# Two-layer feature-interaction tower on one core: the block-diagonal factor of the phi matmuls is built on VectorE in place of GpSimd, and the table gathers are spread over 20 turns a chunk

## The chip, the cores and the metric

One core of one Trainium2 chip. The metric is the device time of one execution in microseconds (us); the median over runs is compared. Engine names in the profile: PE is TensorE (PEld its weight loads), DVE is VectorE, ACT is ScalarE, POOL is GpSimd, SP is SyncE, whose queue issues most DMAs (SPq).

## The reference, cut to what matters

A batch of 512 rows, each with 40 embeddings of 32 numbers gathered from 40 tables. Two interaction layers follow, then a small dense network. In each layer, for every row b and embedding position k:

```python
phi   = einsum('bfk,bgk->bkfg', x0 * wk, xi * wq)      # 40 x 40, then 40 x 200 per (b, k)
alpha = softmax(phi, axis=2)                           # over f, the 40 original fields
x     = alpha * transpose(x0 * wv)[:, :, :, None]
out   = einsum('bkc,cj->bjk', x.reshape(B, K, -1), cw) # 200 outputs; layer 1 takes layer 0's
z     = concat(out0, out1).sum(k)                      # then 416 -> 512 -> 256 -> 1
```

## The kernel before, in words

The batch is worked in 128 quads of 4 rows. A quad puts 4 x 32 (row, k) pairs on the 128 partitions. The work is a software pipeline written out by hand: every engine runs its own `turn(t, ...)` for t from -5 to 129, and in turn t it does different stages of different quads. Engines meet only through counting semaphores, and each engine takes its instructions in the order in which they are written; a wait holds back all that stands behind it on that engine.

The stages of one quad q, with the turn in which each is done:

- Turn q-4, GpSimd: `make_abc` scales the row data loaded as `er`, and `make_phi0` writes the 40 x 40 products into `x0` (two buffers). VectorE subtracts a guard from it (`ends0`, `low`, `guard0`, `shift0`).
- Turn q-3: ScalarE takes the exponential (`exp_0`), VectorE sums and inverts (`sum_0`, `rec_0`), and GpSimd's last work of the turn is `scale_x0` (lines 397 to 404): two products over 128 x 1600 numbers, by `rec0` (line 400) and by the third part of `abc` (line 403). The second one signals `x0_made`.
- Turn q-2: TensorE's turn begins with `turn_x0` (line 733), which waits for `x0_made` and transposes `x0` in 13 pieces (line 739). ScalarE copies them out, `out0_of` (line 803) contracts them with the first layer's weights in two groups, and VectorE's `make_c` (line 504, multiply on line 508) makes layer 1's right factor from the result. Also in turn q-2, GpSimd's `make_as` (line 376) makes `a_s`, the left factor of layer 1, from the row data `ea`; `max_a` (line 510) on VectorE takes its maximum over the fields.
- Turn q-1, GpSimd: `make_w` (lines 362 to 374) subtracts that maximum (`a_m`, line 366) and multiplies by a mask into the block-diagonal `wphi` (line 372; two buffers), the weights of the phi matmuls.
- Turn q: TensorE's `phi_of` (line 774) makes phi in five rounds of 8 fields, with ScalarE's `exp_1` (line 618) behind each. GpSimd makes `vsel` (line 382) and adds two of the five rounds into `pair` (`add_pair`, line 391), so that `sums_of` (line 755) has four rounds of sums in place of five; the round that reads `pair` (r = 1) stands near the end of TensorE's turn, behind phi round 4.
- Turn q+1: the last round of sums (r = 4), the reciprocal `rec_1` (VectorE, line 486), its spread over partitions by TensorE (`spread_rec`, line 817) in two halves, four products `norm` on VectorE (line 498), two behind each half, and the contraction `xsum_of` (line 827).

`a_s` and `a_max` have one buffer each. `make_as` of quad q+1 waits for `am_made` of quad q before it overwrites `a_s`.

TensorE's order in turn t: `z0_of`(t+1), `turn_x0`(t+2), a step of the second contraction where there is one (turns 34 to 129), sums round 4 of t-1, phi 0 of t, first half of `spread_rec`(t-1), phi 1, first group of `out0_of`(t+2), phi 2, second group, second half of `spread_rec`, phi 3, sums 2, xsum 0 and 1 of t-1, phi 4, sums 3, sums 1 (the one that reads `pair`), xsum 2 and 3.

GpSimd's order in turn t: `make_abc`(t+4), `make_phi0`(t+4), `make_w`(t+1), `make_as`(t+2), `make_vsel`(t), `add_pair`(t), gathers, `scale_x0`(t+3). VectorE's order in turn t: `rec_1`(t-1), `norm` 0 and 1 of t-1, `sum_0` and `rec_0` of t+3, `ends0`(t+4), `max_a`(t+2), `norm` 2 and 3, `make_c`(t+2), `low`, `guard0`, `shift0`.

The rows come in four chunks of 32 quads. While the quads of one chunk are worked, GpSimd gathers the next chunk's embeddings by indirect DMAs (`fetch_some`, line 415, 40 for a chunk); `LOOPS` (line 51) says in which turns. Before the change these are turns 2 to 49, 5 gathers in two turns; behind each 16 such turns stands a `prepare` in which TensorE transposes the new embeddings.

The SP queue's turn t has: load of `er` (waits `abc_made`), load of `ea` (waits `as_made`), loads of the step, the doubling of `c` through DRAM and back as `u` (line 250), the spill of xsum.

Of the kernel before, what the change touches and what calls it, by code (L numbers as in the profile page):

```python
# [5 lines left out]
ALU = mybir.AluOpType  # L6
# [5 lines left out]
P = 128  # L12
B, F, K, G = 512, 40, 32, 200
NB = P // K
QUADS = B // NB
KH, KL = 2, 16
# [11 lines left out]
H = G // 2  # L28
XB, XW = 32, F * G // 32
NDENSE, N1, N2 = 16, 512, 256  # L30
FETCH = 5
LAG = 34
RING = 12

def counts(n):

    return not isinstance(n, int) or n > 0


def live(t):  # L40

    return not isinstance(t, int) or 0 <= t < QUADS


def step_of(t):
# [2 lines left out]

LOOPS = [(2, 18, 1, None), (18, 34, 2, None), (34, 50, 3, 0), (50, 66, None, 0), (66, 98, None, 1),
         (98, 124, None, 2)]


def run_turns(engine, turn, prepare, unrolled=False):
# [18 lines left out]
def cin_tower(nc, ids, tables, dense, wa, wq1, wd, cw0, cw1, w1, b1, w2, b2, w3, consts, x_scratch, out):  # L74
    with ExitStack() as ctx:
        def sb(name, shape, dt=F32):
            return ctx.enter_context(nc.sbuf_tensor(name, shape, dt))
# [20 lines left out]
        mask = sb("mask", [P, KL])  # L98
# [17 lines left out]
        abc = sb("abc", [P, 2, 3, F])  # L116
        a_s = sb("a_s", [P, KH * F])
        a_max = sb("a_max", [P, KH])
        a_m = sb("a_m", [P, KH * F])
        ends = sb("ends", [P, 2])  # L120
        wphi = sb("wphi", [P, 2, KH * F * KL])
        vsel = sb("vsel", [P, 2, NB * (KH * Q * K + 1)])
# [39 lines left out]
        pR = psum("pR", [P, 2, 512])  # L162
        pS, pX = pSX[:, 0:G], pSX[:, G:G + XW]
        pZ1 = pO[:, 256:256 + G]
        m0 = pR[:, 0, 2 * G:2 * G + F]
        low0 = pR[:, 0, 2 * G + F:2 * G + 2 * F]

        names = """loaded_idx cw0_turned cw1_turned loaded loaded_top fetched zeroed const_step
            ekf_kept e2_kept rows_stored e_turned e_kept er_loaded ea_loaded abc_made as_made amax_made am_made w_made
# [6 lines left out]
        s = {n: sem(n) for n in names.split()}  # L176
# [14 lines left out]
        def _(sp):  # L191
# [97 lines left out]
            def loop(first, last, chunk):  # L289
                with sp.Fori((first - 1) // 2, (last - 1) // 2 + 1) as m:  # L290
                    turn(m * 2 + 1, 1, chunk)
                    turn(m * 2 + 2, 0, chunk)
# [2 lines left out]
            for t in range(-5, 1):  # L295
                turn(t, t % 2)
            turn_cw1()
            loop(1, 18, None)
            store_rows(1)
            loop(19, 32, None)  # L300
            sp.wait_ge(s["spilled"], 16 * 32)
            sp.wait_ge(s["cw1_turned"], 16 * 14)
            loop(33, 34, 0)
            store_rows(2)
            loop(35, 50, 0)
            store_rows(3)
            loop(51, 64, 0)
            sp.wait_ge(s["spilled"], 16 * 64)
            loop(65, 96, 1)
            sp.wait_ge(s["spilled"], 16 * 96)  # L310
            loop(97, 122, 2)
            for t in range(123, QUADS):
# [29 lines left out]
        def _(pool):  # L342
# [16 lines left out]
                pool.tensor_tensor(abc[:, u, 1:3, :], er[:].unsqueeze(1).to_broadcast([P, 2, F]),  # L359
                                   w_row[:, 2:4, :], ALU.mult).then_inc(s["abc_made"], 1)  # L360

            def make_w(t, u):
                pool.wait_ge(s["amax_made"], t + 1)
                if counts(t):
                    pool.wait_ge(s["w_made"], t)
                pool.tensor_tensor(a_m[:].rearrange("p (h f) -> p h f", h=KH), a_s[:].rearrange("p (h f) -> p h f", h=KH),
                                   a_max[:].unsqueeze(2).to_broadcast([P, KH, F]),
                                   ALU.subtract).then_inc(s["am_made"], 1)
                if counts(5 * (t - 1)):
                    pool.wait_ge(s["phi_made"], t * 5 - 5)  # L370
                pool.wait_ge(s["am_made"], t + 1)
                pool.tensor_tensor(wphi[:, u, :].rearrange("p (f k) -> p f k", k=KL),  # L372
                                   a_m[:].unsqueeze(2).to_broadcast([P, KH * F, KL]),
                                   mask[:].unsqueeze(1).to_broadcast([P, KH * F, KL]), ALU.mult).then_inc(s["w_made"], 1)

            def make_as(t):
                pool.wait_ge(s["ea_loaded"], t * 16 + 16)
                if counts(t):
                    pool.wait_ge(s["am_made"], t)
                pool.tensor_tensor(a_s[:], ea[:], ws[:].rearrange("p h f -> p (h f)"), ALU.mult).then_inc(s["as_made"], 1)  # L380

            def make_vsel(t, u):
# [32 lines left out]
            def fetch_some(t, u, chunk, i):  # L415

                done = EKF1 * (chunk - 1) + i
                if u == 0 and done:
                    pool.wait_ge(s["ekf_kept"], EKF0 + done)
                    pool.wait_ge(s["e2_kept"], EKF0 + done)  # L420
                for f in range(3) if u == 0 else range(3, FETCH):
                    fetch(chunk, i * FETCH + f, stage[:, f, :], s["fetched"])

            def turn(t, u, fetched, chunk):
                if live(t + 4):
                    make_abc(t + 4, u)
                    make_phi0(t + 4, u)
                if live(t + 1):
                    make_w(t + 1, 1 - u)
                if live(t + 2):  # L430
                    make_as(t + 2)
                if live(t):
                    make_vsel(t, u)
                    add_pair(t, u)
                if fetched is not None:
                    fetch_some(t, u, *fetched)
                if live(t + 3):
                    scale_x0(t + 3, 1 - u)
# [9 lines left out]
        def _(dve):  # L448
# [3 lines left out]
            k = s["const_step"]  # L452
# [51 lines left out]
            def make_c(t):  # L504
                dve.wait_ge(s["out0_made"], t + 1)
                if counts(t):
                    dve.wait_ge(s["c_stored"], t * 32)
                dve.tensor_tensor(c1[:], pO[:, 0:G], wq1_row[:], ALU.mult).then_inc(s["c_made"], 1)

            def max_a(t):  # L510
                dve.wait_ge(s["as_made"], t + 1)
                if counts(t):
                    dve.wait_ge(s["am_made"], t)
                dve.tensor_reduce(a_max[:], a_s[:].rearrange("p (h f) -> p h f", h=KH), AX_X, ALU.max
                                  ).then_inc(s["amax_made"], 1)

            def ends0(t, u):
                dve.wait_ge(s["abc_made"], t + 1)
# [25 lines left out]
            def turn(t, u, fetched, chunk):  # L544
                step = chunk is not None and step_of(t)
                if live(t - 1):
                    rec_1(t - 1)
                if step:
                    add_z1(t, chunk)
                if live(t - 1):  # L550
                    norm(t - 1, 1 - u, 0)
                    norm(t - 1, 1 - u, 1)
                if live(t + 3):
                    sum_0(t + 3, 1 - u)
                    rec_0(t + 3)
                if live(t + 4):
                    ends0(t + 4, u)
                if live(t + 2):
                    max_a(t + 2)
                if live(t - 1):  # L560
                    norm(t - 1, 1 - u, 2)
                    norm(t - 1, 1 - u, 3)
                if live(t + 2):
                    make_c(t + 2)
                if live(t + 4):
                    low(t + 4, u)
                    guard0(t + 4, u)
                    shift0(t + 4, u)
# [145 lines left out]
        def _(pe):  # L714
# [187 lines left out]
                              skip_group_check=True)  # L902

            def prepare(c):
                pe.wait_ge(s["exp_made"], 5 * (18 + 16 * (c - 1)))
                turn_e(c)
                pe.wait_ge(s["e_kept"], c + 1)

# [123 lines left out]
```

## Time and profile before

| What | Value |
|---|---|
| Median of 3 runs | 2956.62 us (2954.44 to 2968.44) |
| Profiled execution, own time | 2966.72 us |
| Profiled execution, span of its instructions | 2964.9 us |
| PE busy | 2726.2 us, 92% |
| POOL busy | 2354.0 us, 79% |
| DVE busy | 1984.3 us, 67% |
| ACT busy | 1593.7 us, 54% |
| Chain that ended last | PE 54%, POOL 27%, issue 8%, ACT 6% |

The span runs from the first to the last instruction of one execution. Busy times are sums over the instructions of an engine, and a wait is put down to what came last before the instruction could begin. PEclk or "granted clock" is TensorE's clock as a share of 2.4 GHz; it has two levels, 1.2 GHz (0.5) and 2.4 GHz (1.0), and a value between them is a mix over a stretch.

### The profile page before, as it was taken

To read this page: it belongs to the slowest core of one execution; us is meant where nothing else is said; L and a number is where in the kernel's file an instruction comes from. 1 tells how busy PE (TensorE), PEld (TensorE's weight loads), DVE (VectorE), ACT (ScalarE), POOL (GpSimd) and SP (SyncE) were. 2 spreads that over 40 slices of the span, in tenths; PEclk is the share of its full clock that TensorE was granted. 3 is DMA by queue.
4 is the path that set the end of the run, shared out by engine and by line. 5 is a ranking of instruction groups with operands and counts; after the bars stand their busy time and mean duration, and the time that the engine had idled before them with its cause. 6 is when DMAs were issued, how large, how long until landed. Compare 5 with 4: busy or idle time off the path is not lost.

```text
span 2964.9 us, 104003 instructions
## 1 busy us (share of the span) xinstructions
PE 2726.2 (92%) x43272; PEld 2169.7 (73%) x43272; DVE 1984.3 (67%) x1919; ACT 1593.7 (54%) x1977; POOL 2354.0 (79%) x1444
## 2 busy tenths in 40 slices
PE   0779898899899999999999999999999999999977
PEld 0667777777777777777777777777777877777745
DVE  1356676676667676677777777777777777777630
ACT  1445555555555555565555555555555565655511
POOL 6869888888889888888888888888888888888600
PEclk9899999999999999999999999999999999999979
DMA  3311111111112111121111111111111111111122
GB/s 87 90 44 29 31 27 29 50 26 27 33 31 63 47 44 40 41 67 43 44 45 44 48 42 47 45 43 46 45 47 46 43 45 44 48 43 46 49 69 89
DMA packets 162308, 138.37 MB, mean 47 GB/s; under 512 B 48218, under 2 KB 160794, under 8 KB 162235
## 3 DMA queue, kind: packets, MB, share of 16 engines
q1 hardware_dynamic: 157114, 134.72, 16.2%
q0 software_dynamic: 5120, 2.63, 0.6%
q8 instruction: 51, 0.84, 0.1%
q14 instruction: 23, 0.18, 0.0%
HBM read 89.46 MB, written 55.52 MB: 49 GB/s over the span
## 4 chain that ended last, share of the span: by engine, by line
PE 54%; POOL 27%; issue 8%; ACT 6%; SPq 2%; DMA 1%; DVE 1%; ACTq 0%; POOLq 0%; DVEq 0%
PE pO L812 13%; PE pF L787 12%; PE pSX L835 7%; PE pSX L768 7%; POOL x L403 6%; POOL pair L395 5%; PE pF L739 5%; POOL x L400 5%; POOL x L410 4%; POOL stage L344 4%; PE pR L823 3%; ACT ex L622 2%; PE pSX L840 2%; ACT x L644 1%; PE pO L800 1%
## 5 line engine op out<-in xcount | busy, mean ns | idle before, releaser
L622 ACT ACTIVATE ex<-pF 128x1600 f32<-128x1600 f32 x640 | 967.5, 1512 | 871.3 <-PE pF L787 871.1
L500 DVE TENSOR_TENSOR ex<-ex,pR 128x2000 f32<-128x2000 f32 x512 | 1122.4, 2234 | 188.4 <-PE pR L823 188.4
L787 PE MATMUL pF<-xphi,wphi 32*128 32x200 f32 x10240 | 702.3, 357 | 38.8 <-ACT ex L622 18.4
L812 PE MATMUL pO<-cw_sb,x0T 124*128 124x200 f32 (+1 forms) x3328 | 634.6, 342 | 1.3 <-ACT x0T L609 1.3
L787 PEld LDWEIGHTS pF<-xphi,wphi 32*128 32x128 f32 x10240 | 489.2, 186 | 166.7 <-issue 74.4
L410 POOL TENSOR_TENSOR x<-abc 128x1600 f32<-128x1600 f32 x128 | 368.6, 2880 | 301.8 <-PE pF L739 301.5
L812 PEld LDWEIGHTS pO<-cw_sb,x0T 124*128 124x128 f32 (+1 forms) x3328 | 556.2, 191 | 62.4 <-issue 60.3
L490 DVE RECIPROCAL rec<-pSX 128x200 f32<-128x200 f32 x128 | 180.2, 1408 | 536.4 <-PE pSX L768 536.4
L395 POOL TENSOR_TENSOR pair<-ex 128x1600 f32<-128x1600 f32 x128 | 460.5, 3597 | 29.0 <-ACT ex L622 29.0
L403 POOL TENSOR_TENSOR x<-x,abc 128x1600 f32<-128x1600 f32 x128 | 463.0, 3617 | 10.0
L835 PE MATMUL pSX<-ex,vsel 128*32 128x200 f32 x8192 | 442.2, 335 | 0.0
L400 POOL TENSOR_TENSOR x<-x,rec 128x1600 f32<-128x1600 f32 x128 | 369.4, 2886 | 15.7 <-DVE rec L484 11.2
L768 PE MATMUL pSX<-ex,sel 128*32 128x200 f32 x6144 | 351.8, 348 | 0.3 <-ACT xsum L640 0.3
L372 POOL TENSOR_TENSOR wphi<-a_m,mask 128x1280 f32<-128x1280 f32 x128 | 302.8, 2366 | 23.3 <-PE pF L787 5.2
L739 PE MATMUL pF<-cst,x 128*124 128x128 f32 (+1 forms) x1664 | 228.9, 293 | 78.3 <-POOL x L403 77.8
L835 PEld LDWEIGHTS pSX<-ex,vsel 128*32 128x32 f32 x8192 | 245.5, 111 | 62.3 <-issue 0.5
L823 PE MATMUL pR<-rec,spread 32*128 32x200 f32 x2048 | 244.4, 356 | 26.0 <-DVE rec L490 20.3
L605 ACT COPY x0T<-pF 124x512 f32<-124x512 f32 x384 | 203.5, 593 | 117.9 <-PE pF L739 115.0
L739 PEld LDWEIGHTS pF<-cst,x 128*124 128x124 f32 (+1 forms) x1664 | 201.2, 151 | 82.6 <-issue 74.8
L477 DVE TENSOR_REDUCE sum<-x 128x40 f32<-128x1600 f32 x128 | 232.0, 1812 | 25.6 <-ACT x L644 25.6
L768 PEld LDWEIGHTS pSX<-ex,sel 128*32 128x32 f32 x6144 | 163.9, 111 | 115.9 <-issue 71.5
L541 DVE TENSOR_TENSOR x<-x,pR 128x1600 f32<-128x1600 f32 x128 | 233.1, 1821 | 6.7 <-POOL x L410 2.1
(86 smaller groups left out, 2408.8 us busy)
## 6 DMA issues: line engine op xcount, KB each, us to landing
c_rows<-c SPq DMA_DIRECT2D x256, 100.0 KB
u<-c_rows SPq DMA_DIRECT2D x128, 200.0 KB, 2.4
cwq<-cw_b SPq DMA_DIRECT2D x96, 195.3 KB
x_scratch<-xsum SPq DMA_DIRECT2D x128, 125.0 KB, 2.5
xq<-x_scratch SPq DMA_DIRECT2D x96, 125.0 KB
ex<-cw_b SPq DMA_DIRECT2D x32, 195.3 KB
e_rows<-ekf SPq DMA_DIRECT2D x8, 640.0 KB, 4.0
ea<-e_rows SPq DMA_DIRECT2D x128, 40.0 KB, 1.8
```

The costliest lines, as they stand in the source:

```text
L395: pool.tensor_tensor(pair[:], ex[:, u, :, 0, :], ex[:, u, :, 1, :], ALU.add).then_inc(s["pair_made"], 1)
L400: pool.tensor_tensor(v, v, rec0[:].unsqueeze(2).to_broadcast([P, F, F]), ALU.mult).then_inc(s["x0_scaled"], 1)
L403: pool.tensor_tensor(v, v, abc[:, u, 2, :].unsqueeze(1).to_broadcast([P, F, F]), ALU.mult).then_inc(s["x0_made"], 1)
L410: pool.tensor_tensor(x0[:, u, :].rearrange("p (g f) -> p g f", f=F), abc[:, u, 1, :].unsqueeze(2).to_broadcast([P, F, F]), abc[:, u, 0, :] ...
L500: dve.tensor_tensor(ex[:, u, b, :, :], ex[:, u, b, :, :], pR[:, b % 2, 0:KH * G].unsqueeze(1).to_broadcast([P, Q, KH * G]), ALU.mult).then ...
L622: nc.scalar.activation(ex[:, u, :, r, :], pF[:, :, 0:KH * G], ACT.Exp).then_inc(s["exp_made"], 1)
L739: ins = pe.transpose(pF[0:n, ch // 4, (ch % 4) * P:(ch % 4 + 1) * P], x0[:, u, ch * ROWS0:ch * ROWS0 + n], ident)
L768: ins = pe.matmul(pS[K * b:K * b + K, :], sel[:, h, :], src, start=(r == 2 and h == 0), stop=(r == Q - 1 and h == KH - 1), skip_group_chec ...
L787: ins = pe.matmul(pF[:, b, h * G:(h + 1) * G], wphi[K * b:K * b + K, u, n:n + P], xphi[K * b:K * b + K, u, h * G:(h + 1) * G], start=True, ...
L812: ins = pe.matmul(pO[:, 0:G], x0T[0:n, ch, :], cw0_sb[0:n, ch, :], start=(ch == 0), stop=(ch == NCH - 1))
L823: ins = pe.matmul(pR[:, b % 2, h * G:(h + 1) * G], spread[K * b:K * b + K, h, :], rec1[K * b:K * b + K, :], start=True, stop=True, skip_gr ...
L835: pe.matmul(pX[K * c:K * c + K, 0:G], w[:, h * Q + c, :], ex[:, u, b, c, h * G:(h + 1) * G], start=False, stop=False, skip_group_check=True)
```

## The change

`make_w` goes from GpSimd to VectorE, split in `sub_a` (two `tensor_scalar` subtractions, one for each half, into `a_m`, which now lies in PSUM) and `make_w` (the masked product). `max_a` moves with them: it is now done for quad t+1 in turn t, and all three stand behind `make_c`. GpSimd's `make_as` keeps its place in the turn, and its wait for `am_made` now counts two for each quad. The gathers go from 5 to 4 in two turns and take 20 turns a chunk, in turns 2 to 21, 34 to 53 and 66 to 85; the SP queue's row stores move with the ends of those stretches.

```diff
-FETCH = 5
+FETCH = 4
...
-LOOPS = [(2, 18, 1, None), (18, 34, 2, None), (34, 50, 3, 0), (50, 66, None, 0), (66, 98, None, 1),
-         (98, 124, None, 2)]
+LOOPS = [(2, 22, 1, None), (22, 34, None, None), (34, 54, 2, 0), (54, 66, None, 0), (66, 86, 3, 1),
+         (86, 98, None, 1), (98, 124, None, 2)]
+FETCHED = {c: end for _, end, c, _ in LOOPS if c is not None}
...
-        a_m = sb("a_m", [P, KH * F])
...
+        a_m = pR[:, 1, 2 * G:2 * G + KH * F]
...
-            def make_w(t, u):
-                pool.wait_ge(s["amax_made"], t + 1)
...
             def make_as(t):
                 pool.wait_ge(s["ea_loaded"], t * 16 + 16)
                 if counts(t):
-                    pool.wait_ge(s["am_made"], t)
+                    pool.wait_ge(s["am_made"], t * 2)
                 pool.tensor_tensor(a_s[:], ea[:], ws[:].rearrange("p h f -> p (h f)"), ALU.mult).then_inc(s["as_made"], 1)
...
-                for f in range(3) if u == 0 else range(3, FETCH):
+                for f in range(u * FETCH // 2, (u + 1) * FETCH // 2):
...
-                if live(t + 1):
-                    make_w(t + 1, 1 - u)
                 if live(t + 2):
                     make_as(t + 2)
...
             def max_a(t):
                 dve.wait_ge(s["as_made"], t + 1)
                 if counts(t):
-                    dve.wait_ge(s["am_made"], t)
+                    dve.wait_ge(s["am_made"], t * 2)
...
+            def sub_a(t):
+
+                dve.wait_ge(s["amax_made"], t + 1)
+                if counts(t):
+                    dve.wait_ge(s["w_made"], t)
+                for h in range(KH):
+                    dve.tensor_scalar(a_m[:, h * F:(h + 1) * F], a_s[:, h * F:(h + 1) * F], a_max[:, h:h + 1], None,
+                                      ALU.subtract).then_inc(s["am_made"], 1)
+
+            def make_w(t, u):
+                dve.wait_ge(s["am_made"], t * 2 + 2)
+                if counts(5 * (t - 1)):
+                    dve.wait_ge(s["phi_made"], t * 5 - 5)
+                dve.tensor_tensor(wphi[:, u, :].rearrange("p (f k) -> p f k", k=KL),
+                                  a_m.unsqueeze(2).to_broadcast([P, KH * F, KL]),
+                                  mask[:].unsqueeze(1).to_broadcast([P, KH * F, KL]), ALU.mult).then_inc(s["w_made"], 1)
...
-                if live(t + 2):
-                    max_a(t + 2)
                 if live(t - 1):
                     norm(t - 1, 1 - u, 2)
                     norm(t - 1, 1 - u, 3)
                 if live(t + 2):
                     make_c(t + 2)
+                if live(t + 1):
+                    max_a(t + 1)
+                    sub_a(t + 1)
+                    make_w(t + 1, 1 - u)
...
             def prepare(c):
-                pe.wait_ge(s["exp_made"], 5 * (18 + 16 * (c - 1)))
+                pe.wait_ge(s["exp_made"], 5 * FETCHED[c])
```

## Rows read from the trace of the kernel before

**Rows 1.** The page, busy time, share of the span and instructions of each engine.
```profile
PE 2726.2 (92%) x43272; PEld 2169.7 (73%) x43272; DVE 1984.3 (67%) x1919; ACT 1593.7 (54%) x1977; POOL 2354.0 (79%) x1444
```

**Rows 2.** Busy times by stretch: length, PE, PEld, DVE, ACT, POOL, PEclk, DMA.
```profile
182.00:1254.00 1072.00, 985.67 (x15848) 785.97 (x15852) 727.13 (x684) 598.72 (x736) 937.40 (x597) 0.96 0.14 37
1254.00:2783.00 1529.00, 1514.24 (x24944) 1216.68 (x24936) 1146.24 (x1109) 897.32 (x1111) 1268.52 (x738) 1.00 0.17 46
```

**Rows 3.** Timeline of POOL, one turn without gathers: start, duration, idle before.
```profile
1998.25 3.62 POOL L403 TENSOR_TENSOR x<-x,abc 128x1600 f32<-128x1600 f32 x1
...
2005.62 2.88 POOL L410 TENSOR_TENSOR x<-abc 128x1600 f32<-128x1600 f32 x1 [3.02 <-PE pF L739]
2008.46 0.32 POOL L366 TENSOR_TENSOR a_m<-a_s,a_max 128x80 f32<-128x80 f32 x1
...
2011.25 0.35 POOL L380 TENSOR_TENSOR a_s<-ea,ws 128x80 f32<-128x80 f32 x1
...
2012.26 3.61 POOL L395 TENSOR_TENSOR pair<-ex 128x1600 f32<-128x1600 f32 x1
...
2019.01 3.63 POOL L403 TENSOR_TENSOR x<-x,abc 128x1600 f32<-128x1600 f32 x1
```

**Rows 4.** Timeline of DVE in the same stretch.
```profile
2000.61 0.36 DVE L508 TENSOR_TENSOR c<-pO,wq_row 128x200 f32<-128x200 f32 x1
2000.88 0.25 DVE L527 TENSOR_SCALAR pR<-abc,ends 128x40 f32<-128x40 f32 x1
2001.17 0.27 DVE L534 SCALAR_TENSOR_TENSOR pR<-abc,ends,pR 128x40 f32<-128x40 f32 x1
2001.47 1.82 DVE L541 TENSOR_TENSOR x<-x,pR 128x1600 f32<-128x1600 f32 x1
...
2016.03 0.23 DVE L514 TENSOR_REDUCE a_max<-a_s 128x2 f32<-128x80 f32 x1
```

**Rows 5.** Timeline of all engines: from x0 made to make_c, in three turns.
```profile
520.38 3.01 PE L739 MATMUL pF<-cst,x 128*124 128x128 f32 x13
...
539.79 0.36 DVE L508 TENSOR_TENSOR c<-pO,wq_row 128x200 f32<-128x200 f32 x1
...
738.70 3.62 POOL L403 TENSOR_TENSOR x<-x,abc 128x1600 f32<-128x1600 f32 x1
...
759.62 0.36 DVE L508 TENSOR_TENSOR c<-pO,wq_row 128x200 f32<-128x200 f32 x1
...
1118.34 3.59 POOL L403 TENSOR_TENSOR x<-x,abc 128x1600 f32<-128x1600 f32 x1
...
1122.06 2.08 PE L739 MATMUL pF<-cst,x 128*124 128x128 f32 x13 [1.49 <-POOL x L403]
...
1140.68 0.36 DVE L508 TENSOR_TENSOR c<-pO,wq_row 128x200 f32<-128x200 f32 x1
```

**Rows 6.** Timeline of POOL, a turn with two gathers (the second began at 508.67).
```profile
503.64 3.60 POOL L395 TENSOR_TENSOR pair<-ex 128x1600 f32<-128x1600 f32 x1
507.39 0.98 POOL L344 DMA_INDIRECT stage<-tbl_dram,idx  x1
...
509.64 2.89 POOL L400 TENSOR_TENSOR x<-x,rec 128x1600 f32<-128x1600 f32 x1
```

**Rows 7.** Timeline of PE: the sums that read pair, z0, and the 13 transposes.
```profile
2000.97 0.86 PE L768 MATMUL pSX<-pair,sel 128*32 128x200 f32 x16
...
2003.47 0.52 PE L729 MATMUL pO<-cst,out 128*100 128x4 f32 x4
...
2003.84 1.62 PE L739 MATMUL pF<-cst,x 128*124 128x128 f32 x13
```

**Rows 8.** Busy times by stretch, columns as in rows 2: PE behind a wait.
```profile
519.70:523.40 3.70, 3.70 (x21) 3.36 (x25) 0.00 (x0) 1.52 (x4) 0.42 (x2) 0.50 0.14 44
```

**Rows 9.** Timeline: make_c of turn 0 and the last scale of x0.
```profile
123.72 0.37 DVE L508 TENSOR_TENSOR c<-pO,wq_row 128x200 f32<-128x200 f32 x1 [6.81 <-PE pO L812]
...
2783.61 3.62 POOL L403 TENSOR_TENSOR x<-x,abc 128x1600 f32<-128x1600 f32 x1
```

More of the change, by code:

```diff
@@ L297, in _ @@
             turn_cw1()
-            loop(1, 18, None)
+            loop(1, 22, None)
             store_rows(1)
-            loop(19, 32, None)
+            loop(23, 32, None)
             sp.wait_ge(s["spilled"], 16 * 32)
             sp.wait_ge(s["cw1_turned"], 16 * 14)
-            loop(33, 34, 0)
+            loop(33, 54, 0)
             store_rows(2)
-            loop(35, 50, 0)
+            loop(55, 64, 0)
+            sp.wait_ge(s["spilled"], 16 * 64)
+            loop(65, 86, 1)
             store_rows(3)
-            loop(51, 64, 0)
-            sp.wait_ge(s["spilled"], 16 * 64)
-            loop(65, 96, 1)
+            loop(87, 96, 1)
             sp.wait_ge(s["spilled"], 16 * 96)
@@ L360, in make_abc @@
                                    w_row[:, 2:4, :], ALU.mult).then_inc(s["abc_made"], 1)
-            def make_w(t, u):
-                pool.wait_ge(s["amax_made"], t + 1)
[L364 to L374, printed above, removed]
             def make_as(t):
```

## The prediction

> **What bounds the kernel now.** I read the page first, then the busy times by stretch, then the timelines of single turns. The page shows TensorE at 92% and GpSimd next at 79% [rows 1], which says little of where a turn ends. The stretches say more. While chunks are gathered (48 turns in 1072 us, 22.3 us each) TensorE is busy 985.67 of 1072 us, 92%; in the 74 turns after that (1529 us, 20.66 us each) it is busy 99% at full clock [rows 2]. So there are two regimes. In plain turns TensorE sets the pace. In turns with gathers GpSimd is late: its last product, which signals x0_made, ends at 1121.93, and TensorE's transposes had sat idle 1.49 us for it [rows 5].
>
> In a plain turn GpSimd has room: its last product ends at 2001.87, TensorE begins the transposes only at 2003.84 [rows 3, 7], and make_phi0 waits 3.02 us for those transposes [rows 3]. The reader should see in rows 3 the order of GpSimd's turn: phi0, a_m, wphi, a_s, vsel, pair, the two scalings.
>
> **What is removed.** On GpSimd the step from the start of a_m to the start of a_s goes: 2008.46 to 2011.25, 2.79 us a turn [rows 3]. One gather in two turns moves to later turns; two gathers cost from pair's end at 507.24 to the scaling at 509.64, 2.4 us [rows 6], against 0.1 to 0.2 where none stands there (pair ends at 2015.87, the second scaling begins at 2019.01 after a 2.9 us first one [rows 3, 6]): 2.3 us for the two that each gathering turn has afterwards.
>
> **What is added on VectorE.** max_a is moved (0.23 us, as before). Each tensor_scalar over 128x40 is like line 527, 0.25 us. A step behind an unrelated one starts 0.27 us after it (line 508 to 527), a step that waits for its predecessor 0.29 us after it (527 to 534) [rows 4]. The masked product has 1280 numbers; line 541, with one operand in PSUM too, takes 1.82 us for 1600, so I take 1280/1600 of it, 1.46 us, between 1.3 and 2.9 (twice that, if the broadcast PSUM operand should cost double). It stands behind the subtraction; low, guard and shift follow it, then VectorE waits for the next sums, which I find below more than 12 us away. So the product is costed at nothing; without that cover it would be 1.46 us a turn.
>
> **The wait that is new.** GpSimd's make_as(t+2) keeps its place behind make_phi0 and may start only when am_made says that quad t+1 has been subtracted. That was GpSimd's own previous instruction; it is now VectorE's sub_a(t+1) of the same turn t, behind the four norms and make_c. In the plain turn GpSimd is through with phi0 at 2008.46; make_c of that turn starts 20.66 us after the one at 2000.61, so at 2021.27 [rows 3, 4]. GpSimd would stand there some 14 us. Behind it in its queue are vsel, pair, the gathers and both scalings, so x0_made is late too, and for it TensorE waits at the start of its next turn, then rec_1, the norms, make_c and the next sub_a behind TensorE. This closes a loop of one turn, with no slack in it: its length is the new period. SP's load of ea and what is behind it (loads of the step, the doubling of c) wait for as_made as well, but their data are needed only after the next transposes, 12 us later; I cost that at nothing.
>
> The loop, link by link:
>
> 1. From x0_made to the start of make_c. Three turns show it [rows 5]. At full clock and never waiting: 738.70 + 3.62 = 742.32 to 759.62, 17.30 us. After TensorE had idled 1.49 us: 1121.93 to 1140.68, 18.75 us (the transposes took 2.08 us against 1.62 [rows 7]). After a long wait for a new chunk: 520.38 to 539.79, 19.41 us, plus 0.13 for waking (1121.93 to 1122.06), 19.54 us; the transposes took 3.01 us and the granted clock of that stretch was 0.50, the lower level [rows 8].
> 2. From make_c to the end of sub_a: 0.27 + 0.29 + 0.27 + 0.25 = 1.1 us [rows 4], between 0.8 and 1.4.
> 3. From there to x0_made: 0.1 to wake, then from a_s at 2011.25 to the end of the second scaling at 2022.64, 11.4 us [rows 3]: 11.5 us, and 2.3 more with gathers.
>
> Which value of link 1 applies depends on how long TensorE idles. The sums that read pair began 0.36 us after make_c (2000.61 to 2000.97 [rows 4, 7]). Pair will end 1.1 + 0.1 + 4.6 us (2011.25 to 2015.87 [rows 3]) after make_c, 5.8 us, so TensorE stops 5.4 us there. From those sums to the end of z0 it has 3.0 us of work (2000.97 to 2003.99 [rows 7]), then stops again until x0_made 12.6 us after make_c: 3.8 us at full clock, about 1 to 2 if the 3.0 us run at the lower one, and 2.3 more with gathers. I take 18.75 for plain turns (the row with the like short stop) and 19.54 for gathering turns. The Trainium skill (TensorE: Matmul & The Clock Gate, "HAM oscillation — how this bites in real kernels") says that a kernel whose matmul bursts are parted by long waits is throttled again at each wait and begins each burst slow. By that rule every turn would take 19.54 in link 1, and the time would be 4435.
>
> **The sum.** A plain turn: 18.75 + 1.1 + 11.5 = 31.35 us. A gathering turn: 19.54 + 1.1 + 11.5 + 2.3 = 34.4 us. The loop runs from turn 1 to turn 124, 124 turns, of which 60 gather: 64 x 31.35 + 60 x 34.4 = 4070 us. It starts when x0 of quad 3 is made in turn 0: make_c at 123.72 [rows 9] + 1.1 + 11.5 = 136.3 us. After the last x0 is made (2783.61 + 3.62 = 2787.23 [rows 9]) the kernel had 2964.9 - 2787.23 = 177.7 us to go; one more stop of 5.4 us for pair falls in it, 183 us. Together 136 + 4070 + 183 = 4389 us of span, 1.8 more as the execution's own time (2966.72 against 2964.9). The profiled execution lay 10 us above the median, so I forecast 4385 for the median. Moving three prepares is left at nothing: their transposes fall into TensorE's wait for x0.
>
> **The rivals.**
>
> *The clock stays up.* TensorE's stops are short enough, or the work between them holds the clock: link 1 is 17.30 in all turns, 29.9 and 32.2 us a turn, 124 turns 3846, time about 4155. For it: in plain turns the second stop may be only 1 us. Against it: 1.49 us was enough to slow the transposes [rows 5]. Chance 0.15.
>
> *The clock stays down through the turn.* At the lower level the transposes take 3.01/1.62 = 1.86 times as long [rows 5, 7]. Were all of the 17.30 stretched so, link 1 would be 32.2 us and the time near 6000; VectorE's and ScalarE's parts of it do not stretch, so about half of that excess, some 5100, is the price. Against it: in the turn that started at 0.50 make_c came only 2.1 us later than at full clock. Chance 0.04.
>
> *Faster.* If the wait at make_as were met by the time GpSimd comes to it, GpSimd would be 2.79 us shorter and the gathering turns would fall to TensorE's pace: 48 x (22.3 - 20.66) = 80 us less, about 2877. The point from which it decides: sub_a done by phi0's end, 2008.46 in the plain turn, plus at most the 2.8 us freed. Against it: sub_a stands behind the norms and make_c in VectorE's order, 14 us later. It could be so only if the count that make_as waits for were reached a quad earlier than I read; each quad adds two to it and t * 2 asks for all earlier quads, so it is not. The Trainium skill (GPSIMD Engine Reference, "4.1 Engine selection") gives plain elementwise work on a tile to VectorE and calls GpSimd about twice as slow with two inputs; by that rule alone the move is a gain. Chance 0.03, and 0.01 that gain and wait cancel.
>
> **How the numbers follow.** The forecast as such has 0.77; with link 2's bounds (0.3 us x 124 = 37 us) and link 1 between 18.75 and 19.54 throughout it spans about 4290 to 4480. Down to 4140 the first rival is in too; up to 4500 leaves out the low clock. About 0.5% is what a measurement of this kernel can tell from no change; all cases but the last lie far above it: slower 0.96, same 0.01, faster 0.03.
>
> **What would show it.** Right: GpSimd idle some 13 to 16 us before a_s in each turn, released by VectorE's tensor_scalar; the chain of waits running scalings, transposes, norm, make_c, subtraction in a ring; turns of 31 and 34 us; TensorE near 65% busy, with stops before the sums that read pair and before the transposes; granted clock well under 1.0. Wrong: a_s following phi0 at once, turns near 20.7 us, or a turn of some 26 us that ends with pair.

## The result and the profile after

The changed kernel takes 4334.52 us, the median of 4 runs (4333.29 to 4336.38); the kernel before took 2961.35 on the same chip (2954.44 to 2968.44). The ratio is 1.464, 95% interval [1.4595, 1.4679]: slower by 46%. The profiled execution has a span of 4331.4 us.

Busy time of each engine, from the page, after:

```profile
PE 3165.2 (73%) x43272; PEld 2417.3 (56%) x43272; DVE 2230.3 (51%) x2303; ACT 1622.7 (37%) x1989; POOL 2004.0 (46%) x1188
```

Against [rows 1], GpSimd has lost 350 us of work and VectorE has gained 246, as the change says, and no engine is busy more than three quarters of the span. So the time did not go into the moved work; it went into waiting. The waits view (engine and line, what it waited for: us in total, times, longest us) says who waits:

```profile
POOL a_s L367 <- DVE pR L508: 1786.6, 127, 20.1
DVE rec L475 <- PE pSX L772: 1649.6, 128, 18.8
...
PE pSX L772 <- POOL pair L382: 645.7, 126, 5.5
PE pF L743 <- POOL x L390: 382.6, 125, 19.8
```

These four lines are a ring. GpSimd's a_s waits for VectorE's subtraction (L508), 14.1 us a turn. VectorE's first reciprocal waits for TensorE's sums. TensorE waits for GpSimd's pair and for its last scaling of x, and both stand in GpSimd's queue behind a_s. One gathering turn, from the timeline of all engines (start, duration, idle before and its releaser), shows the links:

```profile
503.98 3.55 POOL L390 TENSOR_TENSOR x<-x,abc 128x1600 f32<-128x1600 f32 x1
507.66 3.03 PE L743 MATMUL pF<-cst,x 128*124 128x128 f32 x13 [3.93 <-POOL x L390]
...
527.12 0.36 DVE L493 TENSOR_TENSOR c<-pO,wq_row 128x200 f32<-128x200 f32 x1
...
527.65 0.42 DVE L508 TENSOR_SCALAR pR<-a_s,a_max 128x40 f32<-128x40 f32 x2
...
528.22 0.35 POOL L367 TENSOR_TENSOR a_s<-ea,ws 128x80 f32<-128x80 f32 x1 [14.57 <-DVE pR L508]
...
532.85 1.56 PE L772 MATMUL pSX<-pair,sel 128*32 128x200 f32 x16 [5.19 <-POOL pair L382]
...
532.95 0.98 POOL L345 DMA_INDIRECT stage<-tbl_dram,idx  x1 [0.15 <-issue]
...
538.16 3.55 POOL L390 TENSOR_TENSOR x<-x,abc 128x1600 f32<-128x1600 f32 x1
```

x0 is made at 503.98 + 3.55 = 507.53. From there to make_c 19.59 us; from make_c to a_s 1.10; from a_s to the next x0 (541.71) 13.49. The turn is 34.18 us. Three plain turns in a row, from the timelines of PE, DVE and POOL (of the first only the transposes):

```profile
3196.67 2.95 PE L743 MATMUL pF<-cst,x 128*124 128x128 f32 x13 [0.91 <-POOL x L390]
...
3223.82 3.58 POOL L390 TENSOR_TENSOR x<-x,abc 128x1600 f32<-128x1600 f32 x1
...
3227.53 1.63 PE L743 MATMUL pF<-cst,x 128*124 128x128 f32 x13 [0.91 <-POOL x L390]
...
3244.97 0.36 DVE L493 TENSOR_TENSOR c<-pO,wq_row 128x200 f32<-128x200 f32 x1
...
3253.49 3.57 POOL L390 TENSOR_TENSOR x<-x,abc 128x1600 f32<-128x1600 f32 x1
...
3257.20 2.84 PE L743 MATMUL pF<-cst,x 128*124 128x128 f32 x13 [1.90 <-POOL x L390]
...
3275.93 0.36 DVE L493 TENSOR_TENSOR c<-pO,wq_row 128x200 f32<-128x200 f32 x1
...
3276.97 0.35 POOL L367 TENSOR_TENSOR a_s<-ea,ws 128x80 f32<-128x80 f32 x1 [13.89 <-DVE pR L508]
...
3284.45 3.56 POOL L390 TENSOR_TENSOR x<-x,abc 128x1600 f32<-128x1600 f32 x1
```

In the second, TensorE stood 0.91 us and ran the 13 transposes at full clock (1.63 us; 1.62 in [rows 7]): x0 to make_c took 17.57 us. In the third it stood 1.90 us, the transposes took 2.84, and the same link took 18.87. The first shows that the length of the stop alone does not decide this: TensorE stood 0.91 us there too, and the transposes took 2.95. Ten of the 64 plain turns ran them in 1.61 to 1.63 us and took 29.4 to 29.7 us; nearly all others took 30.6 to 31.0.

Busy times by stretch (columns as in [rows 2]), gathering turns first, then mostly plain ones:

```profile
231.00:811.00 580.00, 412.26 (x5627) 310.07 (x5627) 289.85 (x289) 212.15 (x257) 278.87 (x171) 0.80 0.07 19
2945.00:4083.00 1138.00, 884.85 (x12431) 683.82 (x12435) 644.96 (x666) 458.96 (x556) 534.13 (x297) 0.87 0.11 31
```

TensorE falls from 92% to 71% of the gathering turns and from 99% to 78% of the later ones, and the granted clock from 0.96 and 1.00 to 0.80 and 0.87.

### The profile page after: what moved, and what is told of

It reads as the page before. It is cut to its first block, busy times and chain, and to the rows that moved or that the text cites. A ratio compares the mean times of both kernels' runs of the same rounds, so it can differ in the third digit from the quotient of the medians.

```text
span 4331.4 us, 104081 instructions
## 1 busy us (share of the span) xinstructions
PE 3165.2 (73%) x43272; PEld 2417.3 (56%) x43272; DVE 2230.3 (51%) x2303; ACT 1622.7 (37%) x1989; POOL 2004.0 (46%) x1188
## 4 chain that ended last, share of the span: by engine, by line
POOL 35%; issue 29%; PE 27%; DVE 5%; ACT 1%; SPq 1%; DMA 1%; POOLq 0%; DVEq 0%; ACTq 0%
POOL x L390 10%; POOL pair L382 10%; PE pF L743 8%; POOL x L387 8%; PE pO L816 7%; PE pF L791 4%; DVE ex L485 4%; POOL stage L345 3%; PE pSX L772 2%; POOL vsel L375 2%; PE pR L827 2%; PE pO L804 1%; POOL ex L345 1%; ACT ex L626 1%; PE pF L853 1%
## 5 line engine op out<-in xcount | busy, mean ns | idle before, releaser
L475 DVE RECIPROCAL rec<-pSX 128x200 f32<-128x200 f32 x128 | 180.2, 1408 | 1649.6 <-PE pSX L772 1649.6
L367 POOL TENSOR_TENSOR a_s<-ea,ws 128x80 f32<-128x80 f32 x128 | 45.1, 353 | 1786.6 <-DVE pR L508 1786.6
L791 PE MATMUL pF<-xphi,wphi 32*128 32x200 f32 x10240 | 705.8, 358 | 17.8 <-ACT ex L626 13.7
L772 PE MATMUL pSX<-pair,sel 128*32 128x200 f32 x2048 | 197.6, 535 | 645.7 <-POOL pair L382 645.7
L743 PE MATMUL pF<-cst,x 128*124 128x128 f32 (+1 forms) x1664 | 365.2, 406 | 382.6 <-POOL x L390 382.6
L839 PE MATMUL pSX<-ex,vsel 128*32 128x200 f32 x8192 | 569.5, 408 | 0.0
L743 PEld LDWEIGHTS pF<-cst,x 128*124 128x124 f32 (+1 forms) x1664 | 315.5, 212 | 393.2 <-issue 375.9
L772 PEld LDWEIGHTS pSX<-pair,sel 128*32 128x32 f32 x2048 | 75.8, 157 | 729.0 <-POOL pair L382 694.6
L609 ACT COPY x0T<-pF 124x512 f32<-124x512 f32 x384 | 222.3, 586 | 527.8 <-PE pF L743 527.6
L772 PE MATMUL pSX<-ex,sel 128*32 128x200 f32 x6144 | 385.7, 374 | 0.3 <-ACT xsum L644 0.3
L839 PEld LDWEIGHTS pSX<-ex,vsel 128*32 128x32 f32 x8192 | 297.0, 138 | 127.2 <-issue 0.5
L644 ACT COPY xsum<-pSX 128x250 f32<-128x250 f32 x128 | 46.8, 366 | 843.6 <-PE pSX L844 843.2
```

The lines of the kernel that those rows point to most:

```text
L743: ins = pe.transpose(pF[0:n, ch // 4, (ch % 4) * P:(ch % 4 + 1) * P], x0[:, u, ch * ROWS0:ch * ROWS0 + n], ident)
L772: ins = pe.matmul(pS[K * b:K * b + K, :], sel[:, h, :], src, start=(r == 2 and h == 0), stop=(r == Q - 1 and h == KH - 1), skip_group_chec ...
L791: ins = pe.matmul(pF[:, b, h * G:(h + 1) * G], wphi[K * b:K * b + K, u, n:n + P], xphi[K * b:K * b + K, u, h * G:(h + 1) * G], start=True, ...
L839: pe.matmul(pX[K * c:K * c + K, 0:G], w[:, h * Q + c, :], ex[:, u, b, c, h * G:(h + 1) * G], start=False, stop=False, skip_group_check=True)
```

## The experiments

The theory: a_s is one buffer, so make_as(t+2) must wait for the subtraction that reads it; since that subtraction is now VectorE's, late in the turn, and pair, the gathers and both scalings are queued behind make_as, a loop through three engines became the period. Rivals: VectorE's added work, the gathers' new order, or the clock set the time.

**A second a_s.** The whole change stays; only the wait loosens by one quad, on a second buffer.

```diff
-        a_s = sb("a_s", [P, KH * F])
+        a_s = sb("a_s", [P, 2, KH * F])
...
-                if counts(t):
-                    pool.wait_ge(s["am_made"], t * 2)
+                if counts(t - 1):
+                    pool.wait_ge(s["am_made"], t * 2 - 2)
```

> a_s has two buffers, so make_as of quad t+2 waits for the subtraction of quad t (a turn earlier) and not for that of quad t+1; all else as in the changed kernel. Theory W (the wait at make_as, one turn long, closes the loop that sets the turn): GpSimd no longer stands before a_s, turns fall to TensorE's pace of about 20.7 us with and without gathers, time 2850 to 2930 us, faster than the kernel before by 1 to 3.5%. Rival V (VectorE's three added instructions, some 2.1 us a turn behind make_c, are on the path themselves): either the time stays above 4100 us, or, if they add just their own length, it is about 3150 us. Rival C (a lower TensorE clock is the cause, not a result): the clock stays near 0.85 and the time above 3500 us.

Measured: 2904.51 us (2901.18 to 2907.79), ratio 0.9807 [0.9789, 0.9825]: 1430 us less than the changed kernel, and 58 less than the kernel before. Nearly all turns are 20.4 to 20.9 us. From the waits view, and GpSimd's timeline around a_s:

```profile
DVE rec L475 <- PE pSX L772: 196.1, 128, 9.7
```

```profile
2002.08 2.88 POOL L397 TENSOR_TENSOR x<-abc 128x1600 f32<-128x1600 f32 x1 [2.99 <-PE pF L743]
2004.91 0.36 POOL L367 TENSOR_TENSOR a_s<-ea,ws 128x80 f32<-128x80 f32 x1
```

a_s follows phi0 at once, and VectorE's 1649.6 us of waiting have become 196.1. VectorE's added work is all still there, so it costs the time nothing that can be seen. The first rival is out.

**The gathers ahead of the wait.** One line is moved: fetch_some stands ahead of make_as.

> The gathers stand ahead of make_as, in the time in which GpSimd waits; all else as in the changed kernel. Theory W: the 2.3 us that two gathers cost in each of 60 turns leave the loop, and those turns become like the plain ones (34.1 to about 30.9 us), so the time falls by 140 to 195 us, to 4140 to 4195 us. Rival G (gathering turns are longer for what follows the gathers, ScalarE's copies or the landing): no change, 4320 to 4350 us.

Measured: 4142.39 us (4141.33 to 4143.45), ratio 1.3986 [1.3958, 1.4014]: 192 us less than the changed kernel, 3.2 us for each of the 60 gathering turns. From GpSimd's timeline:

```profile
511.94 0.98 POOL L345 DMA_INDIRECT stage<-tbl_dram,idx  x1
...
525.28 0.35 POOL L367 TENSOR_TENSOR a_s<-ea,ws 128x80 f32<-128x80 f32 x1 [11.10 <-DVE pR L508]
```

The gathers now fall into the wait, which still ends with L508 (11.10 us, not 14.57), and gathering turns become like plain ones, 30.8 us on average. What stands between the wait and x0_made is on the loop; what stands ahead of it is free. That is 2.4 us of gathers (13.49 us from a_s to x0_made with them, 11.04 without), and some 1 us of link 1, where TensorE's second stop is shorter too (2.06 us in the turn shown, not 3.95).

**The subtraction earlier.** max_a and sub_a go ahead of the last two norms; the masked product stays behind make_c. A wait for rec_spread stands ahead of the subtraction, since TensorE's spreading writes the same tile, pR.

```diff
+                if live(t + 1):
+                    max_a(t + 1)
+                    if live(t - 1):
+                        dve.wait_ge(s["rec_spread"], t * 2)
+                    sub_a(t + 1)
                 if live(t - 1):
...
-                    max_a(t + 1)
-                    sub_a(t + 1)
                     make_w(t + 1, 1 - u)
```

> The changed kernel with max_a and sub_a ahead of the last two norms (behind a wait for the spread that those norms wait for anyway), make_w left behind make_c. Theory W (the period is the loop through sub_a and a_s): two norms (4.4 us) and most of make_c (0.3 us) leave the loop, every turn falls by 4.5 to 5 us, to about 26.1 and 29.4, and the time by 560 to 620 us, to 3715 to 3775 us. Rival O (the period is set by the order of work on VectorE or TensorE as a whole): 4250 us or more.

Measured: 3791.76 us (3789.88 to 3793.64), ratio 1.2819 [1.2743, 1.2894], 543 us less than the changed kernel, and a little above the 3715 to 3775 us expected. That is a dose: the released instruction moves up in VectorE's order, and every turn shortens, on average gathering ones by 5.0 us (to 29.1) and plain ones by 3.6 (to 27.1). I had expected 4.5 to 5 in both. GpSimd's wait, and TensorE's second stop in that turn and in an earlier one, from their timelines:

```profile
3242.82 0.36 POOL L367 TENSOR_TENSOR a_s<-ea,ws 128x80 f32<-128x80 f32 x1 [9.93 <-DVE pR L508]
```

```profile
3226.82 3.03 PE L746 MATMUL pF<-cst,x 128*124 128x128 f32 x13 [3.51 <-POOL x L390]
...
1664.55 1.63 PE L746 MATMUL pF<-cst,x 128*124 128x128 f32 x13 [3.51 <-POOL x L390]
```

The pair now comes sooner, so TensorE is sooner done with what follows and waits for x0 3.51 us instead of 1.90. In most plain turns all 13 transposes then run at the low level (3.03 us), and in the turn shown the sums behind them too (1.56 us, not 1.07): from x0_made to VectorE's first norm it is 8.22 us, against 7.10 in the changed kernel's turn with the stop of 1.90. Two plain turns ran at full clock after a stop of the same length; they took 24.89 and 24.92 us, 4.8 less than the 29.67 of the changed kernel's full-clock turns. So the loop shortened as expected, and the 1.1 us or so that are missing in the others went to the clock.

**make_as at the end of GpSimd's turn**, behind scale_x0, with one buffer.

> One line is moved: make_as stands behind scale_x0 at the end of GpSimd's turn, with one buffer and the same wait. Theory W: what costs is not that make_as waits but what is queued behind it; at the end of the turn nothing is, and the subtraction it waits for is done at about the time the scalings end, so the time is 2860 to 2960 us. Rival V (VectorE's added work is the cost): above 4100 us, or about 3150 us if it adds its own length.

Measured: 3323.54 us (3318.14 to 3333.19), ratio 1.1232 [1.1208, 1.1257], against the 2860 to 2960 I expected: a miss. Turns in which no step of the second contraction is loaded are 20.4 to 20.6 us, as expected; those with one mostly take 23 to 24.6 (plain) and about 27.3 (gathering). From the waits view, and the timeline of one such turn (SPq is SP's DMA queue):

```profile
PE pF L756 <- DMA cwq<-cw_b: 287.2, 91, 11.3
```

```profile
2220.12 0.35 POOL L367 TENSOR_TENSOR a_s<-ea,ws 128x80 f32<-128x80 f32 x1
...
2220.66 0.35 SPq L248 DMA_DIRECT2D ea<-e_rows  x1
...
2221.80 0.29 SPq L275 DMA_DIRECT2D cwq<-cw_b  x1
...
2225.59 0.48 PE L756 MATMUL pF<-cst,xq 128*125 128x128 f32 x2 [2.02 <-DMA cwq<-cw_b]
```

SP's load of ea waits for as_made, and SP issues the step's loads behind it. With a_s late, they are late, and TensorE waits for cwq. It is the same pattern in another queue.

**The same, with the step's loads ahead of the load of ea.**

```diff
-                if live(t + 3):
-                    load_ea(t + 3)
                 if chunk is not None and step_of(t + 1):
                     load_step(t + 1, chunk)
+                if live(t + 3):
+                    load_ea(t + 3)
```

> make_as behind scale_x0 as in the run before, and in SP's turn the loads of the step stand ahead of the load of ea. Theory S (in the run with make_as last, turns without a step took 20.6 us and turns with one 24 to 27, because SP's queue held the step's loads behind the ea load, which waits for make_as): all turns fall to 20.4 to 20.9 us, time 2870 to 2920 us. Rival: it was another wait of the turns with a step (pair, which waited longest by the profile's list): the time stays above 3200 us.

Measured: 2908.21 us (2904.51 to 2910.52), ratio 0.9819 [0.9791, 0.9846], and turns of 20.4 to 20.9 us. Moving two entries of two queues does what a second buffer does, without the buffer, and confirms the cause of the miss.

**What the clock costs.** Three kernels add useless matmuls of constants to TensorE's two stops in each turn of the changed kernel. The first adds 32 of 56 columns before the pair sums and 12 before the transposes.

> The changed kernel with matmuls that serve nothing in TensorE's two stops of each turn: 32 ahead of the sums that read pair and 12 ahead of the transposes, into columns that nothing reads. Theory W with the clock as a second term: the granted clock comes near 1.0, the link from x0 made to make_c falls to 17.3 to 17.6 us, plain turns to about 29.7 and gathering turns to about 32.0 us, time 4100 to 4190 us. Rival L (the lower clock lies beside other waits and costs nothing): 4320 to 4345 us at a clock near 1.0; if the matmuls themselves are late in a stop, slower than 4345 us.

Measured: 4603.81 us (4601.92 to 4605.69), ratio 1.5542 [1.5489, 1.5596]: a miss. The fillers took longer than the stop they were to fill (5.1 us): one row, from PE's timeline, the trace counting two records for each matmul:

```profile
3213.90 7.35 PE L908 MATMUL pSX<-cst 128*128 128x56 f32 x64
```

The next kernel has fewer and shorter ones, 18 and 14 of 32 columns, the second group behind a wait for the end of phi0's shift.

> The changed kernel with matmuls that serve nothing, fewer than in the run before so that none is late: 18 ahead of the sums that read pair (at 0.23 us each, as that run showed, 4.1 us of a stop of 5.1) and 14 ahead of the transposes (3.2 us), the latter behind a wait on VectorE's shift, which is long done there. Theory W with the clock as a second term: the granted clock comes near 1.0, the link from x0 made to make_c falls to 17.3 to 17.6 us, plain turns to about 29.7 and gathering turns to 32.0 us, time 4100 to 4200 us. Rival L (the lower clock lies beside other waits): 4320 to 4345 us.

Measured: 4581.0 us (4573.65 to 4588.35), ratio 1.5487 [1.538, 1.5594]: another miss. From PE's timeline, and the page's list of DMA queues (packets, MB, share):

```profile
3229.33 0.82 PE L733 MATMUL pO<-cst,out 128*100 128x4 f32 x4 [3.52 <-issue]
...
3230.01 6.16 PE L908 MATMUL pR<-cst 128*128 128x32 f32 x28
```

```profile
q8 instruction: 200, 3.28, 0.3%
```

TensorE stood 3.52 us with no wait shown, and the instruction queue moved 200 packets where the changed kernel's moved 56 (429 in the first filler kernel). That the stops come from fetching instructions is likely, but no run separates it. They add up to 51 us here (15 times) and 144 in the first kernel (40 times), less than the 246 and 269 us lost: the fillers ran late as well, the 14 of this row in 6.16 us at a granted clock of 0.50, where 3.2 were expected. So neither kernel prices the clock. The third has few long ones, 5 and 3 of 400 columns.

```diff
+                if live(t - 1) and live(t + 2):
+                    fill(3)
                 if live(t + 2):
                     turn_x0(t + 2, u)
...
+                    if live(t - 1):
+                        pe.wait_ge(s["exp_made"], t * 5 + 5)
+                        fill(5)
                     sums_of(t, u, 1)
...
+            def fill(n):
+                for _ in range(n):
+                    pe.matmul(pF[:, 0, 0:2 * G], ident[0:ROWS0, :], cw0_sb[0:ROWS0, 0:2, :], start=True, stop=True,
+                              skip_group_check=True)
```

> The changed kernel with few, long matmuls that serve nothing, since the runs with many short ones made TensorE's loop so long that its instructions were fetched anew (200 packets on the instruction queue against 56) and it stopped 3.5 us at the turn's start: 5 of 400 columns ahead of the sums that read pair, behind a wait for the last exponential, and 3 ahead of the transposes, some 0.7 us each at full clock. Theory W with the clock as a second term: the granted clock rises well above 0.85, the link from x0 made to make_c comes near 17.6 us, the plain turns near 29.7 us (as those turns of the changed kernel that happened to run at full clock) and gathering turns near 32.0 to 33.0, time 4110 to 4230 us. Rival L (the lower clock lies beside other waits): 4310 to 4345 us. If a filler is late again, above 4345 us, and the turn's own stretches are to be read instead.

Measured: 4270.01 us (4267.66 to 4272.36), ratio 1.4401 [1.4339, 1.4463], 64.5 us less than the changed kernel, and between the two ranges expected. Busy times by stretch, columns as before, then the transposes in a plain and in two gathering turns:

```profile
3000.00:4000.00 1000.00, 895.31 (x11857) 647.08 (x11856) 584.78 (x603) 407.01 (x506) 490.18 (x270) 1.00 0.12 32
300.00:800.00 500.00, 409.50 (x5055) 295.38 (x5057) 249.24 (x247) 183.27 (x223) 237.50 (x145) 0.90 0.07 18
```

```profile
3277.16 1.63 PE L743 MATMUL pF<-cst,x 128*124 128x128 f32 x13 [1.40 <-POOL x L390]
...
714.13 3.03 PE L743 MATMUL pF<-cst,x 128*124 128x128 f32 x13 [3.83 <-POOL x L390]
...
1445.05 1.63 PE L743 MATMUL pF<-cst,x 128*124 128x128 f32 x13 [3.84 <-POOL x L390]
```

The half on plain turns came as expected: in the stretch from 3000 us the clock is 1.00, transposes take 1.63 us though TensorE still stands 1.40 us, and every turn is 29.67 to 29.69 us (the three that follow a stretch of gathers took 34.4 to 36.2). So the clock costs about 1 us of a plain turn of 30.7, and the loop the rest of its excess over 20.7. The half on gathering turns came in a few only: 3.83 us of stop remained, and in most the transposes still took 1.8 to 3.03. But nine of the 60 ran them in 1.63 us, six of these after a stop of 3.84 us, and took 31.9 to 32.2 us, against 34.1 to 34.2 in the changed kernel. Full clock throughout would thus be worth, by my estimate from these turns, 64 x 1 + 60 x 2 = some 180 us, 4150 us in all.

**The old order of gathers in the changed kernel** (five a pair of turns, and the loops that go with it).

> The changed kernel with the gathers of the kernel before (5 in two turns, 16 turns a chunk). Theory W: every gather is on the loop in either way, 120 in all, so only the number of turns that go from a plain to a gathering start changes: 48 turns of about 34.7 us and 76 of 30.9 in place of 60 of 34.1 and 64 of 30.9, 4310 to 4345 us, no change. Rival G (spreading the gathers is worth something by itself): slower by 40 us or more, above 4370 us.

Measured: 4293.83 us (4293.41 to 4294.24), ratio 1.4497 [1.4468, 1.4526], a little below what I expected. Turns alternate between 33.28 us (two gathers) and 34.98 (three); their mean, 34.13, is that of the changed kernel's gathering turns, but there are 48, not 60. Twelve turns at the 3.4 us between a gathering and a plain turn are the 41 us gained; I had put the mean at 34.7. Its two-gather turns are 0.85 us shorter than the changed kernel's. One pair of rows from PE's timelines, both 4.2 to 4.6 us behind x0_made, first the changed kernel, then a two-gather turn of this one:

```profile
546.29 1.40 PE L791 MATMUL pF<-xphi,wphi 32*128 32x200 f32 x16
```

```profile
544.95 0.96 PE L791 MATMUL pF<-xphi,wphi 32*128 32x200 f32 x16
```

TensorE was back at the full level earlier in the turn; why is not settled.

**The new order of gathers alone, in the kernel before.**

> The kernel before with only the gathers changed (4 in two turns, 20 turns a chunk); make_w stays on GpSimd. Theory W: the gathering turns there are bound by GpSimd at 22.3 us with 2.5 gathers; with 2 they take about 21.7, and 12 turns more are of that kind: 60 x 21.7 + 12 x 20.66 less 48 x 22.33 + 24 x 20.66, so 10 to 30 us less, 2930 to 2955 us. Rival G (gathers cost the same wherever they are): 2957 to 2965 us.

Measured: 2922.91 us (2921.21 to 2924.51), ratio 0.9866 [0.984, 0.9892], somewhat below the 2930 to 2955 expected. Gathering turns take 21.07 us against 22.3 [rows 2]. From PE's timeline:

```profile
415.71 1.63 PE L740 MATMUL pF<-cst,x 128*124 128x128 f32 x13 [0.51 <-POOL x L404]
```

With two gathers in every turn TensorE stands 0.51 us before the transposes and stays at full clock, where [rows 5] show 1.49 and 2.08. Of the 58 us that the second a_s gains over the kernel before, some 37 come from the gathers (2959.82 against 2922.91), some 18 from moving the product off GpSimd (2922.91 against 2904.51); the rest is the difference between the two medians of the kernel before (2962.46 and 2959.82).

**The masked product's operand in SBUF**, in the kernel with two a_s: a_m is a tile of SBUF instead of columns of pR.

> The kernel with two buffers of a_s, and a_m in SBUF in place of PSUM, so that the masked product reads both operands from SBUF. Theory P (such a product and GpSimd's products hold each other up): the masked product takes more than 1.6 us on average or GpSimd's pair and scalings grow, VectorE's idle time ahead of rec_1 (196 us in all) is used up and the time rises to 2930 to 3100 us. Rival Q (no contention): the product takes 1.5 us and the time is 2895 to 2915 us, as with PSUM.

Measured: 3002.16 us (2999.33 to 3005.39), ratio 1.0132 [1.0104, 1.016]: 98 us more than with PSUM. Groups of instructions by line and form (total us, mean ns, idle before), first with the operand in PSUM, then in SBUF:

```profile
L508 DVE TENSOR_SCALAR pR<-a_s,a_max 128x40 f32<-128x40 f32 x256 | 54.2, 257 | 4.5
L515 DVE TENSOR_TENSOR wphi<-pR,mask 128x1280 f32<-128x1280 f32 x128 | 190.9, 1491 | 16.2
L360 POOL TENSOR_TENSOR abc<-er,w_row 128x80 f32<-128x80 f32 x128 | 45.3, 354 | 0.0
```

```profile
L508 DVE TENSOR_SCALAR a_m<-a_s,a_max 128x40 f32<-128x40 f32 x256 | 204.3, 839 | 4.5
L515 DVE TENSOR_TENSOR wphi<-a_m,mask 128x1280 f32<-128x1280 f32 x128 | 202.9, 1585 | 16.3
L360 POOL TENSOR_TENSOR abc<-er,w_row 128x80 f32<-128x80 f32 x128 | 161.1, 1258 | 0.0
```

The time was as expected, the place was not: not the product, which is 94 ns longer, nor pair and the scalings, which are no longer than before, but the small subtraction, 0.257 to 0.839 us, and GpSimd's small product, 0.354 to 1.258. All of the 98 us lies in the gathering turns, 22.8 us on average against 21.1; plain turns average 20.8 in both kernels. In a gathering turn the two subtractions come beside GpSimd's last scaling:

```profile
404.92 3.62 POOL L390 TENSOR_TENSOR x<-x,abc 128x1600 f32<-128x1600 f32 x1
...
405.76 2.97 DVE L508 TENSOR_SCALAR a_m<-a_s,a_max 128x40 f32<-128x40 f32 x2
```

They end at 408.73, just behind the scaling (408.54). The Trainium skill (SBUF — State Buffer, "Who interferes with whom") says that an SBUF-to-SBUF tensor_scalar can take the ports that VectorE shares with GpSimd, the other engine standing until it ends, and that a tensor_tensor with two SBUF operands meets GpSimd's reads; the groups agree with both in sign, and the measured sizes decide how much.

## Why the prediction was right, step by step

- **What bounds it: right.** The ring, its order and its release (VectorE's subtraction) are in the waits and in each turn, and a second a_s takes the whole cost away. The price of the wait is the length of the loop, not that of the moved work.
- **Link 1: the numbers right, the way of choosing between them not.** It took 19.5 us in most gathering turns (predicted 19.54) and 18.5 to 19.0 in 52 of 64 plain ones (18.75), with 17.3 to 17.6 in the ten full-clock turns. The rivals' two clocks did not come singly but mixed. The prediction let the length of TensorE's stop decide, because 1.49 us had slowed the transposes in [rows 5]. But the kernel before also has this turn:

```profile
989.90 1.63 PE L739 MATMUL pF<-cst,x 128*124 128x128 f32 x13 [1.50 <-POOL x L403]
```

A stop of 0.91 us in the changed kernel gave both levels as well. And where the transposes took 2.08 us in [rows 5] and the sums behind them 1.56, they took 2.84 and 1.07 in the plain turn above: the low level lay elsewhere in the link and cost about as much. So the fit of 18.75 is in part luck. The rule of the Trainium skill on the clock gate (TensorE: Matmul & The Clock Gate, "HAM oscillation — how this bites in real kernels"), as I applied it, would have had every turn start slow and take 19.54, 4435 us; the gathering turns (transposes of 2.8 to 3.03 us) bear it out, the plain ones only partly: 50 of 64 start slow (2.78 to 3.03) but mostly take some 0.7 us less, and ten do not (1.61 to 1.63).

- **Links 2 and 3: right, each a little long.** make_c to a_s was 1.04 to 1.10 us, not 1.2. a_s to x0_made was 11.04 us plain and 13.49 gathering, not 11.4 and 13.7: in [rows 3] the first scaling still waited about 0.2 us after pair, and in the new loop nothing makes it wait. The two gathers cost 2.45 us, not 2.3.
- **The sum.** Gathering turns averaged 34.1 us (34.4), plain ones 30.7 (31.35). The loop from the first to the last x0_made took 4011.8 us against 4070: 64 x 0.65 + 60 x 0.3 = 60 us too much. The ends were right: 137.1 us before it (136.3) and 182.4 behind it (183). The last step of the sum has a slip: 4389 + 1.8 - 10 is 4381, not 4385.
- **TensorE's stops: right.** 5.1 to 5.2 us before pair's sums (5.4 predicted), 0.9 to 2.3 before the transposes of nearly all plain turns (1 to 2), mostly 3.9 to 4.5 with gathers. **Its busy share: wrong**, 73% and not near 65%: matmuls at the low level are longer and count as busy, 439 us more than before.
- **Costed at nothing: right here.** The product of 1.49 us (1.46 predicted) lies in VectorE's wait for the next sums, which is 10 us or longer in the loop (12.9 on average). SP's loads behind as_made are covered too, but only while the ring is there: put make_as late without it, and they cost 415 us (3323.54 against 2908.21) until reordered.
- **"Faster" lost, for the reason given.** Its price was nearly right for a kernel in which the wait is met: 2877 by TensorE's pace, 2904.51 measured with two buffers. *The clock stays up* was priced about right too: 4155, against some 4150 by the estimate from the kernel with five and three fillers.

## What to carry to other kernels

Before an operation moves to another engine, list who waits on its semaphores because a single buffer is reused, and what is queued behind that waiter; a wait that was free in one engine's order becomes the period when it crosses engines and closes a ring. The cure here was 320 bytes a partition for a second a_s, or the waiter last in its turn with the DMA queue behind it reordered: 1.9% and 1.8% faster than before (the gathers' new order alone gave 1.3%), where the bare change was 46% slower. After each such cure look for the next queue that hangs on the same signal.

## What was not expected of the hardware

- A tensor_scalar of 128x40 writing SBUF took 0.839 us beside GpSimd's products and 0.257 writing PSUM; GpSimd's product of 128x80 beside it went from 0.354 to 1.258 us. The bigger product lost only 0.09 us.
- With 44 and 32 small matmuls more in a turn the instruction queue moved 429 and 200 packets, not 56, and TensorE stopped 40 and 15 times, some 3.5 us each, where it waited for nothing shown. With eight long ones it moved 59, and no such stop is in the list of waits.
- The length of a stop did not tell the level behind it. The transposes took 1.63 us in some turns and about 3 in others behind stops of the same 0.91 us (changed kernel), 3.84 (five and three fillers) and 3.51 (subtraction earlier). The two turns of the changed kernel with 0.91 us that are shown above have the same durations on TensorE from the pair sums to that stop, so the rows of the turn do not tell what decides. Filling the stop ahead of the pair sums brought a whole plain stretch to 1.00, from 0.87, with 1.40 us of stop left.
